# A graph layer: the first aggregation pass moved into the adjacency build

**Profile.** The page is one execution under the profiler, slowest core; times in us unless marked ns, Lnnn a source line. Parts: engine busy times, 40 slices in busy tenths (PEclk is TensorE's granted clock), DMA queues, the critical chain, the costliest instruction groups (busy, mean ns, idle before and its releaser), DMA issues. The chain is left out here.

```text
span 3940.0 us, 59247 instructions
## 1 busy us (share of the span) xinstructions
PE 3573.8 (91%) x18633; PEld 2044.0 (52%) x18634; DVE 1353.3 (34%) x4685; ACT 690.9 (18%) x1593; POOL 240.0 (6%) x255
## 2 busy tenths in 40 slices
PE   3877777769999999999999999999999999767999
PEld 2544444435555555555555555555555555544776
DVE  5888888831111111111111111111121101553444
ACT  0566666620000000000000000000000000332333
POOL 1000000000000000000000000000000000263333
PEclk9999999979999999999999999999999999878999
DMA  6133333359999999945444444698888996335776
GB/s 162 75 134 134 134 134 135 134 207 271 296 299 281 281 289 297 276 158 157 153 156 149 152 153 148 232 321 285 286 285 283 296 302 206 112 116 197 256 231 201
DMA packets 280656, 824.89 MB, mean 209 GB/s; under 512 B 27839, under 2 KB 188919, under 8 KB 278562
## 3 DMA queue, kind: packets, MB, share of 16 engines
q1 hardware_dynamic: 185686, 680.20, 51.4%
q10 hardware_dynamic: 83484, 115.15, 11.1%
q0 software_dynamic: 11312, 27.75, 2.0%
HBM read 601.77 MB, written 233.90 MB: 212 GB/s over the span
## 5 line engine op out<-in xcount | busy, mean ns | idle before, releaser
L1139 PE MATMUL acc<-ring,split 128*128 128x448 f16 x6860 | 1307.5, 353 | 22.8 <-DVE w_rtwo L1166 22.8
L1139 PE MATMUL acc<-ring,other 128*128 128x448 f16 x5488 | 1043.4, 352 | 0.0
L1139 PEld LDWEIGHTS acc<-ring,split 128*128 128x128 f16 x6860 | 672.0, 98 | 650.4 <-DVE w_rtwo L1166 23.5
L1139 PEld LDWEIGHTS acc<-ring,other 128*128 128x128 f16 x5488 | 537.0, 98 | 496.7 <-issue 0.5
L1198 DVE TENSOR_TENSOR tmp<-acc,dinv_b 128x448 f32<-128x448 f32 x126 | 78.4, 622 | 1617.9 <-PE acc L1139 1617.9
L530 DVE TENSOR_SCALAR place<-iota_col,rel 128x392 f16<-128x392 f16 x1568 | 429.2, 316 | 1.2 <-issue 1.2
L816 ACT ACTIVATE stage<-group_ps 128x392 f16<-128x392 f32 x784 | 356.5, 517 | 242.3 <-PE group_ps L671 181.0
L666 PE MATMUL group_ps<-place,lanes 128*128 128x392 f16 x784 | 268.8, 343 | 113.7 <-DVE place L530 62.1
L1056 ACT ACTIVATE other<-r,b_two 128x448 f32 x14 | 8.9, 634 | 1659.4 <-PE r L1114 1659.4
L671 PE MATMUL group_ps<-place,lanes 128*128 128x392 f16 x784 | 269.2, 343 | 0.0
L527 DVE TENSOR_TENSOR lanes<-iota_two,lane_two 128x256 f16<-128x256 f16 x784 | 222.8, 284 | 31.4 <-PE group_ps L671 29.8
(11 more groups left out here) (330 smaller groups left out, 2542.5 us busy)
## 6 DMA issues: line engine op xcount, KB each, us to landing
ring<-adj_d SPq DMA_DIRECT2D x588, 784.0 KB, 4.3
adj_d<-stage SPq DMA_DIRECT2D x14, 5488.0 KB, 16.4
row_d<-blank ACTq DMA_DIRECT2D x20, 3340.5 KB, 28.2
slot_weights<-pack_d SPq DMA_DIRECT2D x42, 898.0 KB, 5.2
part_d<-blank ACTq DMA_DIRECT2D x10, 3340.5 KB, 47.1
rin<-root_d SPq DMA_DIRECT2D x42, 448.0 KB, 5.1
slot_rows<-row_d SPq DMA_DIRECT2D x42, 393.0 KB, 5.7
slot_base<-row_d SPq DMA_DIRECT2D x21, 393.0 KB, 6.2
```

The source lines that it names most:

```text
L1139: m = nc.tensor.matmul(acc[b][k][:, :], src[:, h, part, k * P:(k + 1) * P], ring[:, i, r, :], start=(h == 0 and part == 0), stop=(h == TIL ...
```

**Starting point.**

| | before |
|---|---|
| median time, us | 3942.69 |
| time of the profiled execution, us | 3941.78 |
| span of its profile, us | 3940.0 |
| PE busy, us (share) | 3573.8 (91%) |
| DVE busy, us (share) | 1353.3 (34%) |
| ACT busy, us (share) | 690.9 (18%) |
| POOL busy, us (share) | 240.0 (6%) |
| DMA moved, MB | 824.89 |

**Task.**

```python
def arma_conv(x, edge_src, edge_dst, init_w, w, root_w, b, num_layers=3):
    deg = segment_sum(ones, edge_dst); dinv = where(deg > 0, deg ** -0.5, 0)
    norm = dinv[edge_src] * dinv[edge_dst]
    root = einsum('nf,kfg->nkg', x, root_w)
    for t in range(num_layers):
        h = einsum('nf,kfg->nkg', x, init_w) if t == 0 else einsum('nkf,kfg->nkg', out, w)
        h = segment_sum(h[edge_src] * norm, edge_dst)
        out = relu(h + root + b)
    return out.mean(axis=1)

xn = layernorm(x)
h = relu(arma_conv(xn, ..., init_w1, w1, root_w1, b1))      # K=2 stacks of 128
latent = relu(arma_conv(h, ..., init_w2, w2, root_w2, b2))  # K=2 stacks of 64
x = x + fc2(relu(fc1(latent))) + attention(xn)              # k, v normed per head; kv = k^T v / N
x = x + experts(layernorm(x))                               # 6 experts, top 2
```

**Change tried.** The rows' own work leaves the build and forms a sweep of its own ahead of it, after the degrees, so that the opening rows can be scaled and split as they leave PSUM (`low`, `high`). In the build the 196 matmuls of the first pass over window w - 1 are spread between the groups of window w, reading the block from `stage` while it is still on chip; their sums, projections and new rows follow in window w + 1. The attention's small products run among the groups of window 0. The passes behind it are five instead of six, and start without the splitting; the zero fill issues two chunks per window instead of one. The build's loops over pairs are now written out. Lines marked "+" outside any function are from the three blocks in this order: the sweep (DVE, PE, ACT), the build (SP, ACT, DVE, PE), the passes.

```diff
+            LAG = 12
+            QUAD = 4
+            STEPS = TILES + LAG
...
+                    def low(j):
+                        dve.wait_ge(f_hi, j + 1)
+                        nc.vector.scalar_tensor_tensor(other[:, j, 1, :], h_ps[j % 2][:, :], dinv[:, j:j + 1], other[:, j, 0, :], ALU.mult, ALU.subtract).then_inc(f_lo, 1)
...
+                    for j in range(STEPS):
+                        if j + 2 < TILES:
+                            normed(j + 2)
+                        if j == 2:
+                            dve.wait_ge(t_sq, 2)
+                            newton(nc, t, dn[:, 4, :], dn[:, 3, :], dn[:, 1, :])
+                            t.then(nc.vector.tensor_tensor(dinv[:, :], dn[:, 4, :], dn[:, 0, :], ALU.mult))
+                            assert t.n == DINV, t.n
+                        if j == 6:
+                            dve.wait_ge(t_back, 1)
+                            nc.vector.tensor_copy(by_tile[:, 1, :], h_ps[1][0:TILES, 0:P]).then_inc(t_dn, 1)
+                        if 1 <= j <= TILES:
+                            reduced(j - 1)
+                        i, f = divmod(j - SUB - 1, SUB)
+                        if f == SUB - 1 and 0 <= i + 1 < BATCHES:
+                            variances(i + 1)
+                        if 0 <= i < BATCHES:
+                            if f == 0:
+                                roots(i)
+                            scaled(i * SUB + f)
+                        if j >= LAG:
+                            low(j - LAG)
...
+                    turned(0)
+                    for j in range(STEPS):
+                        if j + 1 < TILES:
+                            turned(j + 1)
+                        if j == 5:
+                            pe.wait_ge(t_v, DINV)
+                            nc.tensor.transpose(h_ps[1][0:TILES, 0:P], dinv[:, :], ident[:, :]).then_inc(t_back, 1)
+                        if j < TILES:
+                            projected(j)
+                        q, piece = divmod(j - QUAD, QUAD)
+                        if 0 <= q < len(quads):
+                            rooted(q, piece // 2, piece % 2)
+                        if 0 <= j - SUB - 2 < TILES:
+                            summed(j - SUB - 2)
+                        if j >= LAG:
+                            opening_rows(j - LAG)
...
+                    def kv_out(j):
+                        act.wait_ge(f_k, j + 1)
+                        if j >= 2 * SUB:
+                            act.wait_ge(f_kv, j - 2 * SUB + 1)
+                        nc.scalar.activation(kvs[:, j % (2 * SUB), :, 0:64], kv_ps[:, :, :], ACT.Copy)
+                        if j >= 1:
+                            act.wait_ge(f_red, j)
+                        nc.scalar.activation(sq[:, :, :], kv_ps[:, :, :], ACT.Square).then_inc(f_ke, 1)
...
+                    def high(j):
+                        act.wait_ge(f_h, j + 1)
+                        act.wait_ge(f_xs, 32 * batch_done(j))
+                        nc.scalar.activation(other[:, j, 0, :], h_ps[j % 2][:, :], ACT.Copy, scale=dinv[:, j:j + 1]).then_inc(f_hi, 1)
+
+                    turned_out(0)
+                    for j in range(STEPS):
+                        if j + 1 < TILES:
+                            turned_out(j + 1)
+                        if j == 1:
+                            act.wait_ge(t_sq, 1)
+                            nc.scalar.activation(dn[:, 3, :], dn[:, 2, :], ACT.Sqrt).then_inc(t_sq, 1)
+                        if j < TILES:
+                            kv_out(j)
+                        q, piece = divmod(j - QUAD, QUAD)
+                        if 0 <= q < len(quads) and piece % 2 == 1:
+                            root_out(q, piece // 2)
+                        i, f = divmod(j - SUB, SUB)
+                        if f == 0 and 0 <= i < BATCHES:
+                            act.wait_ge(f_b, i + 1)
+                            nc.scalar.activation(root[:, :, :], inv[:, :, :], ACT.Sqrt).then_inc(f_sq, 1)
+                        if j >= LAG:
+                            high(j - LAG)
...
+        acc = [bank(f"first_sum{k}", [P, 512]) for k in range(2)]
+        pj = [bank(f"pj0{k}", [P, 512]) for k in range(2)]
...
+                def rows_out(p):
+                    sp.wait_ge(z_lo, (p + 1) * SUB + 2)
+                    sp.dma_start(fresh_d[:, p * SUB:(p + 1) * SUB, :, :], fresh[:, :, :, :]).then_inc(z_rows, 16)
+
+                for w in range(WINS):
+                    b = w % 2
+                    sp.wait_ge(z_hid, w + 1)
+                    sp.dma_start(rin[:, :, :], root1_d.rearrange("p (k n) -> p k n", k=2)[:, :, w * WIN:(w + 1) * WIN]).then_inc(z_in, 16)
+                    sp.dma_start(dinv_w[:, :], dinv_d.rearrange("h (o p) -> o (h p)", o=1)[:, w * WIN:(w + 1) * WIN].broadcast_to([P, WIN])).then_inc(z_in, 16)
+                    if w >= 3 and w % 2 == 1:
+                        rows_out((w - 3) // 2)
+                    sp.wait_ge(b_free, (w + 1) * PER + BANKS)
+                    sp.dma_start(adj_d[w], stage[:, b, :, :].rearrange("p h n -> p (h n)")).then_inc(b_stored[b], 16)
+                for p in range(PAIRS - 3):
+                    sp.wait_ge(z_rows, 16 * (p + 2))
+                    sp.dma_start(split[:, p * SUB:(p + 1) * SUB, :, :], fresh_d[:, p * SUB:(p + 1) * SUB, :, :]).then_inc(z_back, 16)
+                rows_out(PAIRS - 1)
...
+                def high(pair, u):
+                    j = pair * SUB + u
+                    act.wait_ge(z_pr, j + 1)
+                    if u == 0:
+                        act.wait_ge(z_rows, pair * 16 + 16)
+                    nc.scalar.activation(fresh[:, u, 0, :], pj[u % 2][:, 0:D], ACT.Copy, scale=dinv[:, j:j + 1]).then_inc(z_hi, 1)
+
+                def quick():
+                    hooks = {13 + 6 * n: n for n in range(4)}
+                    for w in range(WINS):
+                        for at in range(PER):
+                            turned_out(w, at)
+                            if w >= 2 and at in hooks and hooks[at] < len(TAKEN[w % 2]):
+                                high((w - 2) // 2, TAKEN[w % 2][hooks[at]])
+                    for u in range(SUB):
+                        high(PAIRS - 1, u)
...
+                def finished(pair, b):
+                    w = pair * 2 + b
+                    dve.wait_ge(z_sums, w + 1)
+                    dve.wait_ge(z_in, pair * 64 + (b * 32 + 32))
+                    v = Steps(dve, z_v, w * 4)
+                    for k in range(2):
+                        one = hid[:, k, b * WIN:(b + 1) * WIN]
+                        v.then(nc.vector.tensor_tensor(one, acc[k][:, 0:WIN], dinv_w[:, :], ALU.mult))
+                        v.then(nc.vector.tensor_tensor(one, one, rin[:, k, :], ALU.add))
+                        m = nc.vector.tensor_scalar(one, one, 0.0, None, ALU.max)
+                    m.then_inc(z_hid, 1)
+
+                def rows(pair, u):
+                    j = pair * SUB + u
+                    hi, lo, ps = fresh[:, u, 0, :], fresh[:, u, 1, :], pj[u % 2][:, 0:D]
+                    dve.wait_ge(z_hi, j + 1)
+                    nc.vector.scalar_tensor_tensor(lo, ps, dinv[:, bass.ds(j, 1)], hi, ALU.mult, ALU.subtract).then_inc(z_lo, 1)
...
+                mixing = {0: scales, 8: wo_in, 12: left_in, 20: both_in, 30: queries_in, 42: mix_in}
+
+                def quick():
+                    hooks = {15 + 6 * n: n for n in range(4)}
+                    for w in range(WINS):
+                        for at in range(PER):
+                            pair, gp = w // 2, w % 2 * PER + at
+                            group(pair, gp, (pair * PG + gp) % GPI)
+                            if w == 0 and at in mixing:
+                                mixing[at]()
+                            if w >= 2 and at == 1:
+                                finished((w - 2) // 2, w % 2)
+                            if w >= 2 and at in hooks and hooks[at] < len(TAKEN[w % 2]):
+                                rows((w - 2) // 2, TAKEN[w % 2][hooks[at]])
+                    finished(PAIRS - 1, 0)
+                    for u in TAKEN[0]:
+                        rows(PAIRS - 1, u)
...
+                def passed(pair, b, lo, hi):
+                    w = pair * 2 + b
+                    for n in range(lo, hi):
+                        h, rest = divmod(n, 4)
+                        if n == 0:
+                            pe.wait_ge(b_free, (w + 1) * PER + BANKS)
+                            pe.wait_ge(z_hid, w + 1)
+                        k, half = divmod(rest, 2)
+                        m = mm(acc[k][:, 0:WIN], other[:, h, half, k * P:(k + 1) * P], stage[:, b, h, :],
+                               start=(h == 0 and half == 0), stop=(h == TILES - 1 and half == 1), skip_group_check=True)
+                        if n == 4 * TILES - 1:
+                            m.then_inc(z_sums, 1)
+
+                def projected(pair, b, u):
+                    j = pair * SUB + u
```

(194 more changed lines are left out.)

649 lines of the change are left out of this document (250 added, 399 removed).

**Estimate beforehand.** PE was taken to set the pace: 119 + 8 + 265 + 847 + 50 + 20 = 1309 us to the second pass against 1386 us, 77 us won; less 20 us gaps and 35 us stall, some 22 us; forecast 3918 us, 3850 to 3985 us.

**Effect.** Change in run time: -2.5%.

The kernel after takes 3841.55 us (median of four runs, 3836.63 to 3850.21) against 3942.33 us before (four runs): ratio 0.9747, 95% interval 0.9729 to 0.9765, so 2.5% faster, about 101 us. The profiled execution took 3850.21 us and its span is 3848.3 us, the slowest of the four runs, so the two traces differ by 91.7 us only.

A forecast was written before the change was run, and what follows sets the result against it.

The forecast's parts named there:

- the mechanism that was forecast: Before the first pass: moving that pass's 2,744 matmuls into the build wins only time in which PE stands idle or slow.
- the sweep's size: Rows' own work ahead of the build: about 285 us of PE's 541 us, estimated at 265 us as a PE-bound sweep.
- The old first pass: Kernel before: PE full for 534 us, with the second pass starting at 1386 us.
- The fill's stall: Behind the 690 us zero fill, ScalarE issues the next pass's root copies late: about 35 us of stall.
- The prediction's own terms: Whole kernel: 77 us won ahead of the second pass, less 20 us of gaps and 35 us of stall, some 22 us left.
- The build: Build with the first pass inside: PE sets the pace, twelve windows of 61 us, first two 59 and 56 us, 847 us.
- gaps: Semaphore gaps, counted beside the 847 us of the build: about 20 us.
- tail and start of the passes: Behind the build: the last window's pass alone, 50 us, and the passes' start, 20 us.
- finishing operations: Once a window in the build, DVE stops for six of them: an estimated 4 us that PE can't bridge.
- The other side that was named: Build windows of 66 us instead of 61, from gaps, with a stall of 80 us: about 4005 us; slower had chance 0.31.
- hand-over between sweep and build: Between sweep and build: the 8 us in the sum for the second pass's start.

**Why the prediction was wrong in size.**

The forecast was 3918 us, some 25 us faster; measured were 3841.55 us, 101 us faster. The direction held, and so did the mechanism that was forecast; the time fell 8 us under the range, because the win was sized at a quarter of what it is.

**The main cause of the outcome.** PE now runs the first pass in time that it spent waiting in the build. In the old build, DVE, which makes the one-hots, was busy for 600 of 678 us, and PE waited for it and for ScalarE's copies (engine and line, what it waited for, us in total, times, longest):

```profile
PE group_ps L666 <- DVE place L530: 62.1, 63, 4.3
PE group_ps L666 <- ACT stage L816: 46.9, 48, 4.6
DVE split L536 <- issue: 35.9, 7, 5.3
```

With 188 of every 196 matmuls of the pass left out of the new build, PE waits 134.9 us for one-hots and the kernel takes 3556.28 us. So these matmuls cost 285 us where they now stand; back to back, at 189 ns each, they would take 498 us, and the whole pass took 546 us by itself. With the same matmuls in one run per window instead of spread between the groups the kernel takes 4061.42 us, 220 us more: the interleaving is the gain. Against it stands the sweep, no longer hidden in the build: without those matmuls, sweep and build reach the next pass at 995 us, where the old kernel was there at 852 us. The difference, 546 - 291 - 143 us up to the second pass, is 112 us, of which 20 us are lost behind it in the profiled execution.

One part of the change was never run alone. The 35.9 us in which DVE waited for nothing that the profile shows are one wait at the start of the old build and one of 5.2 to 5.4 us at each of the six turns of its loop over pairs, where PE stood still too (up to 4.3 us for DVE, then up to 4.6 us for ScalarE). The new build's loops are written out, and with those 188 matmuls left out DVE is busy for 583 of its 594 us. So the written-out loops can be a part of what was won; no run shows how large a part. They are not enough: the kernel with the pass in one run has them too and is slower than the old one.

**The step that failed: the sweep's size.** The prediction took the build's PE busy time of 541 us, subtracted 256 us for the group matmuls, called the remaining 285 us the rows' own work, and sized the sweep at 265 us. The sweep takes 217 us, at 4.18 us a tile, 205 us for 49 tiles. The busy time is a union of records, and a record holds latency that costs a following matmul nothing: in a full stream a matmul of 448 columns has a record of 352 ns and stands 189 ns behind the one before (196 of them take 37.24 us), and one of 392 columns has a record of 329 ns at 166 ns. Some 163 ns of every record are latency, and where PE waits between matmuls, as in the old build, they count as busy. So does time at the lower clock: the granted clock of the old build is 0.94 in the mean, so some 81 of its 678 us (0.06 / 0.5 x 678) were at 1.2 GHz, while the sweep has 0.99. The subtraction priced the group matmuls as a full stream at the full clock and left all of this to the rows' own work. Making the root products in matmuls of 128 columns again, as the old build did, lengthened the sweep by 2.5 us only, with PE busy for 212.5 us. So the rows' own work needs nothing like 285 us, and the new form of its root products does not explain the 48 us. How the excess divides between latency and clock was not measured.

The Trainium skill (TensorE: Matmul & The Clock Gate, Single matmul latency) gives an isolated bf16 matmul at the full clock a constant part of 166 ns beside its columns; this trace agrees for f16, as 448 and 392 columns at 2.4 GHz are 187 and 163 ns, which leaves 165 and 166 ns of the records, whose ends are modelled in a profile. The Trainium skill (Perfetto Trace Analysis, Identifying the Most-Contended Engine) says that the busy share of matmuls is not a good measure of how close TensorE is to its peak, because pipelined instructions look smaller in the trace; here they look larger, 352 ns at a spacing of 189 ns, and a size taken from busy time was some 70 us too long (285 against 212 to 217 us).

**Smaller terms.** The old first pass was taken from 852 to 1386 us; the next one's first matmul stood at 1398.2 us, 12 us more to win. The fill's stall was forecast at 35 us, with a fill of 690 us. The cause was right: ScalarE issues the zero fill until 1937 us and copies the root products only then. But the issues take 607 us in all (1329.7 to 1936.7 us). PE waits 12.9 us for them, and with the copies moved to DVE the passes are 15.8 us shorter in the trace, so the term was 16 us there; the medians differ by 7.5 us. The prediction's own terms leave 22 us, which is 3921 us and not 3918 us.

**What held.** The build was forecast at 847 us plus 20 us for gaps, and takes 861 us; tail and start of the passes at 70 us, and take 78 us. Six matmuls in 1.08 us from one group to the next show that the interleaving adds no gaps, and in a window with finishing operations PE idles 3.3 us, where 4 us were forecast. That the build still came within 6 us is in part luck: instead of the 20 us of gaps it lost time to the clock, which the forecast took as full and which is 0.96 in the mean, so some 69 of the 861 us (0.04 / 0.5 x 861) were at 1.2 GHz. The other side that was named, windows of 66 us, did not come: from one window's first finishing operation at 453.0 us to that of the twelfth after it at 1208.0 us a window took 62.9 us. Together: 48 us from the sweep, 6 us from the build, 12 us from the old pass and 15 us from what is lost behind (20 us instead of 35 us), less 4 us of hand-over between sweep and build (12 us instead of 8 us) and 8 us of tail and start, are 69 us, which lead from 3918 us to the profile's span of 3848.3 us; the median lies another 7 us lower.

**What to carry to other kernels.**

Time in which an engine waits for another's products can hold other work. Here that work had to stand in pieces between the waits: about four matmuls between two groups won, and one run of 37 us lost 220 us against it, as DVE can work only four groups ahead; lengths between the two were not run. Size work of PE that is to move by its columns and by the spacing in a full stream, not by busy time minus something, for busy time in a stalled stretch holds latency and time at the lower clock. And when a stage is removed, look at what had been paced by it: here the zero fill lost a pass to hide in, and an engine that also issues transfers stood in its own queue.

**What the runs showed of the hardware.**

An engine that issues transfers is held by them. Before, an issue into `part_d`, right behind one into `row_d`, took ScalarE 10.6 to 12.9 us, and one into `row_d`, some 25 us or more behind the last, 0.4 us. After, with the DMA share at 1.01 to 1.05, the issues take 21 us in the median and up to 32 us, and ScalarE's next copy starts at 1937.0 us, when the last of them has ended.

In the wait of 12.9 us the granted clock falls (0.56 of the full one from 1925 to 1937 us), and behind it, up to 1943.4 us, it reads 0.50: the next four matmuls of 448 columns in f32 take 3.36 us, and four such take 1.67 us later in the same pass. That is the level of 1.2 GHz against 2.4 GHz. Some 6 us at half speed are 3 us lost, an estimate, and with them the wait's cost of 16 us and not 13 us is accounted for. The stretch before the second pass (1259 to 1286 us, PE idle) reads 0.50 as well. The Trainium skill (TensorE: Matmul & The Clock Gate, What's actually happening) has the clock at half rate when PE has been idle, and the trace agrees.
